# GpSimd's order of stores and loads in the preparation of binary weights: quarters and raw bytes ahead of the previous unit's sums; a later wait for G

### What does this kernel compute?

```python
xn = _layernorm(x)                                  # x: (4, 8192, 1024)
# attention in the frequency domain
k = fft(xn @ Wk.T + bk); v = fft(xn @ Wv.T + bv); q = fft(xn @ Wq.T + bq)
kv = cumsum(k * v, axis=1)
queried = kv * conj(q)
queried = queried / (1e-09 + norm(queried, axis=-1))
attn = real(ifft(queried)) / sqrt(d)
# feed-forward with binary weights: True is +1, False is -1
h = s0 * dense(k0, concat([xn, -xn]))               # 2048 -> 4096
h = s1 * dense(k1, relu(h) * 2)                     # 4096 -> 4096
h = s2 * dense(k2, relu(h) * 2)                     # 4096 -> 1024
out = x + attn + h
```

### Which lines change?

GpSimd's function `store_unit` is cut in two, `store_quarters` (which also loads raw bytes) and `store_sums`. A list `STORE_ORDER` is made from `OWN_WORK`: each unit's quarters are inserted directly ahead of the last sums in the list so far, those of the unit before. Unit 0 and the units from 40 on still go through `store_unit`, in the old order. TensorE's wait for G (`s_sg`) moves from the end of `carry_sums` to the first inverse transform.

```diff
+def store_order():
+    jobs = []
+    for t in range(NST):
+        for _, what, n in OWN_WORK[t]:
+            if what == "inverse":
+                jobs.append((t, "inverse", n))
+                continue
+            at = len(jobs)
+            while at and jobs[at - 1][1] != "sums":
+                at -= 1
+            jobs.insert(at - 1 if at else len(jobs), (t, "quarters", n))
+            jobs.append((t, "sums", n))
+    return jobs
+
+STORE_ORDER = store_order()
+FIRST_OF_LAST = next(job for job in STORE_ORDER if job[0] == NST - 1)
...
         def inverse(t, tci):
 
             q = 4 * t + tci
+            if q == 0:
+                te.wait_ge(s_sg, 16)
             te.wait_ge(s_z, NMB * (t + 1))
...
         carry_sums()
-        te.wait_ge(s_sg, 16)
...
-            if layer == 0:
+            return dst
+
+        def store_quarters(u):
+
+            if u < FIRST_UNITS:
                 load_raw(u + 1)
                 if u == FIRST_UNITS - 1:
                     load_raw(u + 2)
             g.wait_ge(s_pq, u + 1)
-            g.dma_start(dst[:, 0:3], w8q[u % 2][:].rearrange("p (r k) -> p r k", r=3)).then_inc(s_po[u % 2], 16)
-            if layer and u + 2 < len(UNITS):
+            g.dma_start(sums_of(u)[:, 0:3], w8q[u % 2][:].rearrange("p (r k) -> p r k", r=3)).then_inc(s_po[u % 2], 16)
+            if u >= FIRST_UNITS and u + 2 < len(UNITS):
                 load_raw(u + 2)
+
+        def store_sums(u):
+
             g.wait_ge(s_pa, u + 1)
-            if layer:
+            if u >= FIRST_UNITS:
                 g.wait_ge(s_pe, u + 1 - FIRST_UNITS)
-            g.dma_start(dst[:, 3:7], w8s[u % 2][:].rearrange("p (r k) -> p r k", r=4)).then_inc(s_ps[u % 2], 16)
+            g.dma_start(sums_of(u)[:, 3:7], w8s[u % 2][:].rearrange("p (r k) -> p r k", r=4)).then_inc(s_ps[u % 2], 16)
...
-        for t in range(NST):
-            if t == NST - 1:
+        for t, what, x in STORE_ORDER:
+            if (t, what, x) == FIRST_OF_LAST:
 
                 g.wait_ge(s_xnw, 16 * NST)
                 g.wait_ge(s_xn, NTC * N_LN)
                 load_tokens(0)
-            for at, what, n in OWN_WORK[t]:
-                if what == "inverse":
-                    store_inverse(t - 1, n)
-                else:
-                    store_unit(n)
+            if what == "inverse":
+                store_inverse(t - 1, x)
+            elif what == "quarters":
+                store_quarters(x)
+            else:
+                store_sums(x)
```

More of the change, by code:

```diff
@@ L2041, in load_raw, with sums_of @@
                 g.dma_start(raw_t[h % 2][:], kraw.ap()[h]).then_inc(s_pl[h % 2], 16)
-        def store_unit(u):
+        def sums_of(u):
             layer, a, b = UNITS[u]
@@ L2057, in store_unit @@
             g.wait_ge(s_pq, u + 1)
-            g.dma_start(dst[:, 0:3], w8q[u % 2][:].rearrange("p (r k) -> p r k", r=3)).then_inc(s_po[u % 2], 16)
-            if layer and u + 2 < len(UNITS):
+            g.dma_start(sums_of(u)[:, 0:3], w8q[u % 2][:].rearrange("p (r k) -> p r k", r=3)).then_inc(s_po[u % 2], 16)
+            if u >= FIRST_UNITS and u + 2 < len(UNITS):
                 load_raw(u + 2)
+        def store_sums(u):
             g.wait_ge(s_pa, u + 1)
-            if layer:
+            if u >= FIRST_UNITS:
                 g.wait_ge(s_pe, u + 1 - FIRST_UNITS)
-            g.dma_start(dst[:, 3:7], w8s[u % 2][:].rearrange("p (r k) -> p r k", r=4)).then_inc(s_ps[u % 2], 16)
+            g.dma_start(sums_of(u)[:, 3:7], w8s[u % 2][:].rearrange("p (r k) -> p r k", r=4)).then_inc(s_ps[u % 2], 16)
+        def store_unit(u):
+            store_quarters(u)
+            store_sums(u)
         def store_inverse(t, tci):
```

### What did one profiled run look like?

The page is one execution under the profiler, slowest core; times in us unless marked ns, Lnnn a source line. Parts: engine busy times, 40 slices in busy tenths (PEclk is TensorE's granted clock), DMA queues, the critical chain, the costliest instruction groups (busy, mean ns, idle before and its releaser), DMA issues.

```text
span 2824.8 us, 51979 instructions; the slowest of 8 cores (2786.4 to 2824.8 us)
## 1 busy us (share of the span) xinstructions
PE 2732.6 (97%) x17627; PEld 1695.8 (60%) x17636; DVE 2058.0 (73%) x3118; ACT 900.4 (32%) x1327; POOL 422.7 (15%) x612
## 2 busy tenths in 40 slices
PE   8989999989999999999999999999999999999999
PEld 4444444434444444447888844488887446888864
DVE  6768888787588886766675767856667686675668
ACT  7647877765111113411111143111112421111111
POOL 7301222321122221010010000000001000010100
PEclk9999999999999999999999999999999999999999
DMA  9888999955799996386565545766666377665677
GB/s 291 252 202 236 241 268 241 289 187 165 226 280 280 289 276 211 111 283 209 182 214 199 183 158 186 253 214 191 196 200 196 115 244 261 187 207 185 186 271 260
DMA packets 215714, 623.17 MB, mean 221 GB/s; under 512 B 54944, under 2 KB 56992, under 8 KB 209824
## 3 DMA queue, kind: packets, MB, share of 16 engines
q1 hardware_dynamic: 143360, 333.54, 40.0%
q0 software_dynamic: 68352, 272.67, 30.1%
q10 hardware_dynamic: 3744, 13.63, 1.7%
HBM read 454.08 MB, written 157.29 MB: 216 GB/s over the span
## 4 chain that ended last, share of the span: by engine, by line
PE 77%; DMA 9%; DVE 7%; issue 3%; ACT 2%; SPq 0%; DVEq 0%; ACTq 0%; POOL 0%; POOLq 0%
PE pd L1035 36%; PE pd L1013 12%; PE pd L1021 11%; PE pd L1045 11%; PE pd L901 3%; DMA raw<-kraw 2%; DMA ring<-w2c 2%; DMA w1c<-w8s 2%; PE pd L799 1%; PE pd L820 1%; DVE four L1544 1%; DMA sG<-Gm 1%; ACT w8s L1150 1%; DVE stats L1351 1%; DVE kv L1559 1%
## 5 line engine op out<-in xcount | busy, mean ns | idle before, releaser
L1286 ACT ACTIVATE snap<-pd,s_scales 128x512 f32<-128x512 f32 x588 | 402.9, 687 | 1644.5 <-PE pd L1035 831.3
L1035 PE MATMUL pd<-jitP,ring 128*128 128x256 f16 x5376 | 595.7, 273 | 6.0 <-DMA ring<-w1c 3.0
L1035 PEld LDWEIGHTS pd<-jitP,ring 128*128 128x128 fp8e4 x5376 | 526.5, 98 | 68.3 <-issue 6.7
L1035 PE MATMUL pd<-r0P,ring 128*128 128x256 f16 x4032 | 447.5, 273 | 0.1
L1035 PEld LDWEIGHTS pd<-r0P,ring 128*128 128x128 fp8e4 x4032 | 394.3, 98 | 46.8 <-issue 0.6
L1045 PE MATMUL pd<-ring,op 128*128 128x512 fp8e4 x1792 | 390.7, 380 | 9.9 <-DMA ring<-w2c 8.2
L1021 PE MATMUL pd<-r0P,ring 128*128 128x512 f16 x1792 | 386.9, 379 | 0.0
L1045 PEld LDWEIGHTS pd<-ring,op 128*128 128x128 f16 x1792 | 175.0, 98 | 224.8 <-issue 17.0
L1021 PEld LDWEIGHTS pd<-r0P,ring 128*128 128x128 fp8e4 x1792 | 175.3, 98 | 211.4
L1013 PE MATMUL pd<-xr,ring 128*128 128x512 f16 x1024 | 237.1, 384 | 2.4 <-ACT squares L1245 2.4
L1013 PE MATMUL pd<-xcP,ring 128*128 128x512 f16 x768 | 183.0, 381 | 17.3 <-ACT snap L1286 14.2
(11 more groups left out here) (195 smaller groups left out, 3068.4 us busy)
## 6 DMA issues: line engine op xcount, KB each, us to landing
ring<-w1c SPq DMA_DIRECT2D x182, 512.0 KB, 4.6
ring<-w1d SPq DMA_DIRECT2D x168, 512.0 KB, 4.2
ring<-w2c SPq DMA_DIRECT2D x112, 512.0 KB, 5.4
r1d<-stage POOLq DMA_DIRECT2D x128, 256.0 KB, 5.2
op<-r1d POOLq DMA_DIRECT2D x16, 2048.0 KB, 10.6
raw<-kraw POOLq DMA_DIRECT2D x56, 512.0 KB, 8.8
din<-w1c POOLq DMA_DIRECT2D x28, 1024.0 KB, 9.2
xring<-x_extra SPq DMA_DIRECT2D x32, 512.0 KB, 7.8
```

The lines of the kernel that those rows point to most:

```text
L1035: mm = te.matmul(bank[:, mi * 256:(mi + 1) * 256], w[:, at:at + 128], rhs, start=(prod in OPENS and kt == 0 and mi == 0), stop=(prod in (" ...
L1286: sc.activation(snap[i][q][:], banks[0][q], AF.Copy, scale=scale).then_inc(s_snap, 1)
```

### What were the times without the change?

| what | value |
|---|---|
| time, median | 2868.89 us |
| the profiled execution: its time, span of its slowest core | 2826.37 us, 2824.8 us |
| TensorE (PE) busy | 2732.6 us (97%) |
| VectorE (DVE) busy | 2058.0 us (73%) |
| ScalarE (ACT) busy | 900.4 us (32%) |
| GpSimd (POOL) busy, without its DMA issues | 422.7 us (15%) |
| 400 to 500 us: PE, DVE busy, DMA share | 96.05 us, 84.73 us, 0.99 |
| 500 to 600 us: PE, DVE busy, DMA share | 85.15 us, 84.33 us, 0.81 |
| raw load, median from issue to landing | 8.8 us |

### Did it help?

The edit cost 0.91% of the run time.

The changed kernel is slower: in runs side by side it took 2870.40 us (median) where the kernel before took 2850.69 us. These medians include runs in which the cores of a die had a lower clock; without them the ratio is 1.0091 with a 95% interval of 1.0063 to 1.0119, so the change costs about 26 us (0.0091 of 2850.69). The forecast was 47 us more.

The account below looks back on a forecast made before the run. VectorE's work plus its transfer waits was taken to bound the stage. New pair waits of 82 to 101 us less 37 us saved gave 45 to 64 us, taken as 47 us more: 2916 us, range 2858 to 2960 us.

Parts of the forecast that it names:

- The main cause: GpSimd's queue: each sums store stands behind the next unit's quarters and raw load, so VectorE waits in pairs, 82 to 101 us.
- VectorE as the pace-setter: From about 170 to 590 us, VectorE's work plus its waits on transfers give the stage's length; TensorE only follows.
- TensorE's lower clock: Rival named with the experiments, not in the prediction: the new order costs through TensorE's clock; no size or chance given.
- the price of a pair: VectorE stands still about 6.8 to 8.4 us in each of twelve pairs in tiles 2 to 7: 82 to 101 us.
- the freer DMA engines of a longer stage: In the longer stage DMA engines are freer, so 47 us was taken from the 45 to 64 us of added time.
- Earlier loads: Units behind layer 0: loads start sooner, so nearly all of 22.3 us on raw bytes and 10.5 us on w8s can go.
- The wait for G: TensorE's 3.5 us wait goes away, but VectorE is behind TensorE there, so it counts for nothing.
- Layer 0: Of its 23.3 us of raw waits, only unit 3's load stood behind a sums store, worth about 4 us.

### Why was the prediction right in direction and too high in size?

The stage meant here is the elementwise stage, from VectorE's first broadcast product to its last, about 186 to 585 us before the change. VectorE prepares binary weights in it unit by unit; a pair is two units that it prepares back to back, and the sums of a unit go through one of two buffers called w8s, from which GpSimd stores them. Means are of cores 0 to 5, whose clock was not low at the start, where no other core is named.

**The main cause held.** The kernel got slower because the store that frees w8s is issued too late and VectorE stands still for it, as the forecast said. With the change each unit's sums store waits in GpSimd's queue behind the next unit's quarters and raw load, and the raw load waits until VectorE has finished that next unit's sums. Where VectorE prepares a pair, the second unit can't overwrite its w8s buffer until that late store has landed. VectorE's waits for w8s grew from 12.3 to 74.8 us a core, its waits for raw bytes fell from 38.3 to 7.8 us, and the stage grew by 34.6 us (399.1 to 433.7 us). With a third w8s buffer under the same order of stores, the w8s waits were 10.0 us a core and the time was that of the kernel before (ratio 0.9985, interval 0.9954 to 1.0017), against 1.0091 for the change as made. With only the first unit of each pair put back behind the sums, the ratio was 1.0013 (0.9978 to 1.0048).

**VectorE as the pace-setter held.** The forecast read this from the list of waits, where VectorE waits for transfers and hardly ever for TensorE, and counted every microsecond of such waits into the time. Inside the stage VectorE was busy for 331 us in both kernels and waited 5.2 us for anything but transfers in both; its waits for transfers grew by 34.7 us (43.2 to 77.9 us), and the stage by 34.6 us. TensorE's lower clock in the changed kernel is no rival: cores 0 and 1 had a mean granted clock of 0.95 and 0.94 in the stage and took 432.6 and 435.7 us for it, cores 2 to 5 had 0.89 and took 428.9 to 441.0 us.

**The step that failed is the price of a pair.** The forecast put 6.8 to 8.4 us on each of twelve pairs, 82 to 101 us, from stores that land in 8.8 to 10.37 us, as in the kernel before, and are issued 2.0 us before they are needed. On core 2 the second units of the pairs waited 61.2 us in all, 5.1 us each: their twelve stores landed in 7.65 us on average (3.79 to 12.69) and were issued 2.55 us ahead. Another 12.5 us fell on first units of pairs, which the forecast had at nothing; together 73.8 us, against 82 or more. The forecast did name the freer DMA engines of a longer stage, but took little off for it. The runs support that reason without proving it: the twelve stores took 10.06 us before, 7.65 us in the stretched stage, where the engines' share between 280 and 420 and between 420 and 500 us was 0.81 and 0.68 instead of 1.02 and 0.98, and 10.76 us in the same order with the third buffer, at a share of 1.06 and 0.99. But the other sums stores landed no faster in the changed kernel (8.88 us) than before (9.04 us), so the place in the queue may count too; how much each is worth stays open.

**The sum, term by term.** The forecast's 47 us were some 84 us of new waits less 37 us of old ones. The profiles show 74.8 us of new waits on w8s, less 30.5 us of raw waits and 12.3 us of old w8s waits that went, so 32.0 us; the spans grew by as much (2812.9 to 2844.9 us), and the timed runs by 26 us (18 to 34 us by the interval). That 2870.40 us lies inside the forecast's 2858 to 2960 us says little: the range was counted from 2868.89 us, and the kernel before took 2850.69 us when it ran beside the changed one, so the differences are what can be compared.

**Earlier loads were a second step that failed, hidden by the first.** The forecast took 22.3 us of raw waits behind layer 0 as gone because the loads start sooner. They did go, but not for that reason alone. With the third buffer, under the same order, 29.3 us of raw waits a core were there (35.9 us before, 7.7 us in the changed kernel; eight cores): the stage was short again, the DMA engines were full, and a raw load landed in 9.9 us (median, core 2) where it took 7.3 us in the stretched stage. Also, a load can't go before VectorE has freed its raw buffer, whatever the order of the stores. On core 2 the six units that waited for raw bytes before had their loads issued 8.55 us ahead of need before, 9.86 us with the third buffer, and 13.09 us in the changed kernel, where VectorE's waits for w8s gave them time. So in part one wait took the place of another. With the third buffer and half the bytes in each raw load from unit 10 on, the ratio was 0.9924 (0.9889 to 0.9959) and the stage 372.8 us against 396.4 us before (eight cores). Full engines, the load's own length and the two raw buffers are not told apart.

**The wait for G was rightly counted as nothing.** G is a matrix that is loaded by DMA and that TensorE waited for just ahead of the stage (3.5 us on core 2). With nothing but this wait moved, the time was 1.0012 of that before (0.9975 to 1.0048), and the stage began no earlier (184.8 us against 184.0 us, mean of cores 4 to 7); the interval leaves room for 0.2%.

**Layer 0 was put too low.** The forecast took 4 us of the 23.3 us of raw waits in layer 0 (units 0 to 7) as gone. On core 2, 12.9 us went (23.3 to 10.4 us): the 7.68 us of unit 3, the one whose load had stood behind a sums store, and 5.2 us of other units. With the new order for layer 0 alone, these waits fell from 23.3 to 10.5 us and the stage by 5.7 us in the profile (eight cores), but the ratio was 0.9995 (0.9966 to 1.0024), which leaves open whether any of it reaches the end.

### What carries over to other kernels?

In a queue that issues in order, as GpSimd's did here, a store that frees a buffer should not be put behind a wait for the next user of the same set of buffers: count how many units ahead the writer runs, and compare with the number of buffers. Before you credit earlier loads with the waits that they end, look at what frees the buffer that they load into, and at the DMA share of the stage; near 1.0 they may land late again. And price a new wait with the landing time that the stage will have with the wait in it, not with that of the full stage before.

### What did the runs show of the hardware that was not expected?

TensorE's busy time hid most of the lost time: between 280 and 500 us on core 2 it was busy for 205.14 us after and 203.22 us before, with 879 against 978 matmul records. Its mean granted clock from 280 to 420 and from 420 to 500 us was 0.88 and 0.81 of full speed, where it had been 0.95 and 1.00. The timeline of TensorE on core 2 in one stretch, after and then before (start us, us, instruction), shows it at work:

```profile
436.88 4.38 PE L920 MATMUL pd<-xn_f,Ak 128*128 128x512 f16 x16
441.08 4.38 PE L920 MATMUL pd<-xn_f,Av 128*128 128x512 f16 x16
445.29 4.38 PE L920 MATMUL pd<-xn_f,Aq 128*128 128x512 f16 x16
```

```profile
430.34 3.62 PE L901 MATMUL pd<-xn_f,Av 128*128 128x512 f16 x16
433.79 3.62 PE L901 MATMUL pd<-xn_f,Aq 128*128 128x512 f16 x16
437.24 3.62 PE L901 MATMUL pd<-xn_f,Ak 128*128 128x512 f16 x16
```

Sixteen matmuls took 4.38 us in place of 3.62 us, back to back. In the changed kernel that lengthened nothing by itself, since cores 0 and 1 had a mean clock of 0.95 and 0.94 in the stage, cores 2 to 5 had 0.89, and the first two were no faster (432.6 and 435.7 us against 428.9 to 441.0 us). But it makes a TensorE that is held back by another engine look almost fully busy. Why the clock was lower on some cores and not on others stays open.
